# Low one-hots of eight tiles from one comparison, into a ring of sixteen, beside a key ring of five

### What is the reference?

```python
def _gcn_conv(x, W, b, src, dst, n_nodes):
    h = x @ W
    s = jnp.concatenate([src, loop]); d = jnp.concatenate([dst, loop])
    deg = jax.ops.segment_sum(ones, d, num_segments=n_nodes)
    dinv = jnp.where(deg > 0, jax.lax.rsqrt(deg), 0.0)
    norm = dinv[s] * dinv[d]
    msgs = h[s] * norm[:, None]
    return jax.ops.segment_sum(msgs, d, num_segments=n_nodes) + b

x = x + conv(relu(conv(relu(layernorm(x)), W1, b1)), W2, b2)      # the two convolutions
msg = relu(concat(h[src], edge_attr) @ W_msg + b_msg)             # the message layer
out = x + relu(layernorm(concat(h, mean(msg by dst)) @ W_upd + b_upd) * gamma + beta + h)
```

### What was edited?

The low one-hots are no longer made tile by tile with a `tensor_scalar`, but for all eight tiles of a supertile at its first tile, with one `tensor_tensor` of 128x1024 elements whose operands are the iota row repeated over the tiles (f16) and the eight keys spread along the columns (f32). The ring for them has sixteen tiles in place of eight. The ring of `key_oh` and `carry_oh` holds five tiles in place of six.

```diff
-        KR, LR = 6, 8
+        KR, LR = 5, 2 * TILES
         key_oh = sb("key_oh", [P, KR, NK], bf16)
         lo_oh = sb("lo_oh", [P, LR, P], bf16)
         carry_oh = sb("carry_oh", [P, KR, HB], bf16)
@@ tile(q, t) of VectorE
                     if T >= KR:
                         dve.wait_ge(s_built, T - KR + 1)
-                    dve.tensor_scalar(lo_oh[:, T % LR, :], iota_key[:, 0:P], lo_key[:, q, r, j:j + 1], None, ALU.is_equal)
+                    if j == 0:
+                        dve.tensor_tensor(lo_oh[:, T % LR:T % LR + TILES, :], bc_mid(iota_key[:, 0:P], TILES), bc_free(lo_key[:, q, r, :], P),
+                                          ALU.is_equal)
                     last = dve.tensor_scalar(key_oh[:, T % KR, :], iota_key[:, :], hi_key[:, q, r, j:j + 1], None, ALU.is_equal)
```

### Where does the old version spend its time?

One profiled execution on the slowest core, in us unless ns is written; L12 is line 12 of the kernel. 1 busy time (PEld: TensorE's weight loads), 2 busy tenths in 40 slices (PEclk: granted clock), 3 DMA queues, 4 the chain that ended last, 5 costly groups with the idle time before them and its releaser, 6 DMA issues.

```text
span 2285.7 us, 43850 instructions
## 1 busy us (share of the span) xinstructions
PE 1701.2 (74%) x13649; PEld 1425.9 (62%) x13649; DVE 1145.1 (50%) x4204; ACT 835.0 (37%) x2244; POOL 1426.9 (62%) x1490
## 2 busy tenths in 40 slices
PE   2996799999999487898884666676666657666664
PEld 2995567767677365666664566565665656666664
DVE  3856889888897113444342334333434433443343
ACT  1747777777787101110011222222222222222222
POOL 0000776666663077777764777777777777777775
PEclk9977899999999788999996777777787777768776
DMA  3002455464544847777756744343334433434431
GB/s 84 1 0 95 146 187 180 152 222 147 203 163 142 309 152 251 268 245 260 246 167 191 202 106 113 103 108 112 104 107 113 113 103 108 112 99 112 112 104 45
DMA packets 237239, 330.80 MB, mean 145 GB/s; under 512 B 27841, under 2 KB 202416, under 8 KB 233696
## 3 DMA queue, kind: packets, MB, share of 16 engines
q1 hardware_dynamic: 172260, 208.45, 27.2%
q0 software_dynamic: 56576, 115.96, 18.6%
q10 hardware_dynamic: 8188, 3.92, 0.7%
HBM read 249.28 MB, written 78.95 MB: 144 GB/s over the span
## 4 chain that ended last, share of the span: by engine, by line
POOL 42%; PE 24%; issue 19%; DMA 5%; DVE 5%; SPq 2%; ACT 1%; POOLq 0%; ACTq 0%; DVEq 0%
POOL gbuf L653 30%; POOL gbuf L616 11%; PE banks L1170 10%; PE banks L1159 5%; PE banks L1002 4%; DMA gbuf<-table,idx_ring 3%; PE banks L1187 2%; DMA arena<-in_src 2%; SPq L566 1%; DMA arena<-in_edge_attr 1%; PE banks L1026 1%; PE banks L1163 1%; DVE key_oh L1631 1%; DVE oh L1644 1%; DVE carry_oh L1634 0%
## 5 line engine op out<-in xcount | busy, mean ns | idle before, releaser
L653 POOL DMA_INDIRECT gbuf<-table,idx_ring x832 | 790.5, 950 | 288.7 <-issue 248.3
L616 POOL DMA_INDIRECT gbuf<-table,idx_ring x624 | 605.6, 970 | 552.5 <-ACT idx_ring L831 287.7
L1170 PE MATMUL banks<-arena 128*128 128x320 bf16 x3822 | 612.3, 303 | 6.4 <-issue 5.2
L1302 PE MATMUL banks<-oh,gbuf 128*128 128x75 f32 x1664 | 257.2, 310 | 227.7 <-ACT gbuf L952 227.4
L1170 PEld LDWEIGHTS banks<-arena 128*128 128x128 bf16 x3822 | 345.0, 99 | 126.4 <-issue 6.8
L1302 PEld LDWEIGHTS banks<-oh,gbuf 128*128 128x128 f32 x1664 | 241.2, 225 | 238.6 <-issue 238.4
L1808 DVE TENSOR_TENSOR gbuf<-banks,gbuf 128x512 f32<-128x512 f32 x208 | 141.4, 690 | 449.5 <-DMA gbuf<-table,idx_ring 408.2
L1322 PE MATMUL banks<-w_edge,arena 128*128 128x128 f32 x1664 | 280.7, 337 | 105.8 <-ACT arena L942 105.7
L1322 PEld LDWEIGHTS banks<-w_edge,arena 128*128 128x128 f32 x1664 | 259.8, 246 | 134.1 <-issue 96.1
L856 ACT ACTIVATE arena<-banks 128x300 f32 x520 | 234.9, 452 | 113.9 <-PE banks L1163 83.3
L952 ACT ACTIVATE gbuf<-gbuf 128x512 f32<-128x512 f32 x208 | 128.5, 629 | 359.0 <-DVE gbuf L1808 358.9
(11 more groups left out here) (194 smaller groups left out, 1529.5 us busy)
## 6 DMA issues: line engine op xcount, KB each, us to landing
arena<-in_edge_attr SPq DMA_DIRECT2D x104, 512.0 KB, 4.4
strips_dram<-arena SPq DMA_DIRECT2D x13, 4000.0 KB
arena<-strips_dram SPq DMA_DIRECT2D x13, 4000.0 KB, 14.5
gbuf<-table,idx_ring POOLq DMA_INDIRECT x1456, 2.6
table<-arena SPq DMA_DIRECT2D x12, 384.0 KB, 4.5
table<-split_buf SPq DMA_DIRECT2D x12, 384.0 KB
arena<-table SPq DMA_DIRECT2D x12, 384.0 KB, 6.9
dinv_bc<-dinv_dram SPq DMA_DIRECT2D x12, 256.0 KB
```

What stands on the lines that cost most here:

```text
L616: pool.indirect_dma_start(out=G_split[:, u, j, :], out_offset=None, in_=split_tables[ph], in_offset=bass.IndirectOffsetOnAxis(ap=idx_ring[ ...
L653: pool.indirect_dma_start(out=G[:, u, j, :], out_offset=None, in_=msg_table, in_offset=bass.IndirectOffsetOnAxis(ap=idx_ring[:, u, j:j + 1 ...
L1170: last = pe.matmul(bank[:, 0:WS], splits[:, h, part, :], strip[:, h, :], start=h == 0 and part == 0, stop=h == HI - 1 and part == PARTS - 1)
L1302: last = pe.matmul(banks[6 + u % 2][:, 0:W], G[:, u, j, :], oh[:, u % 2, j, :], start=j == 0, stop=j == TILES - 1)
```

### How long did it take before?

| | value |
|---|---|
| time, median of 3 runs | 2290.3 us (2286.58 to 2292.33) |
| the profiled execution, time | 2287.65 us |
| its span | 2285.7 us |
| busy of the span: PE, DVE, ACT, POOL | 74%, 50%, 37%, 62% |
| window products (L1159), first and last start | 222.5 and 738.7 us |
| low one-hots (L1630) | 520 instructions, 165.3 us, mean 318 ns |
| key one-hots (L1631) | 520 instructions, 221.3 us, mean 426 ns |
| carry one-hots (L1634) | 507 instructions, 143.4 us, mean 283 ns |
| window products (L1159, 300 columns) | 1040 matmuls, 230.1 us |
| strip products (L1170, both convolutions) | 3822 matmuls, 612.3 us |

### Faster or slower?

New time over old: 1.0026, so close to no change.

The changed kernel takes 2294.89 us (median of 13 runs, 2291.12 to 2300.59), the kernel before, run beside it, 2289.12 us (13 runs). The ratio is 1.0026 with a 95% interval of 1.0018 to 1.0035: 5.8 us slower, between 4.1 and 8.0. The profiled execution took 2294.77 us, with a span of 2292.8 us.

A forecast was written before the change was run, and what follows sets the result against it. TensorE was taken to bound most of each strip-building period, VectorE only tiles 5 to 9. About 4 us lost there over 13 periods, with little ring cost, gave +2 to +4 us: 2292 us, between 2281 and 2302.

The forecast's parts named there:

- forecast sum: First convolution's strip building: about 4 us lost over 13 periods, shorter key ring costing little; +2 to +4 us in all.
- The cost of the wide comparison: VectorE's low one-hots: one 1024-column tensor_tensor costs 1.2 us at most, near 1.15, against 1.36 us for eight small ones.
- where TensorE sets the pace: Most of the strip building's period: VectorE's saving, about 0.2 us per supertile, 13 us over 65, is mostly worth nothing there.
- The price of a period: VectorE, tiles 5 to 9: tile 8 pays 0.98 us more, four tiles save 0.68 us; 0.3 us more per period.
- The shorter key ring at no cost: Key ring of five tiles should cost little: adds at tiles 4, 20 and 32 already hold VectorE five tiles ahead.
- The rival: TensorE's starved time comes from VectorE's total load; 13 us saved come through nearly whole, near 2279 us; chance faster 0.17.

### Why the prediction held, and what it had not seen

**The main cause: the work of eight tiles stands in one lump, at a place where TensorE waits for VectorE.** At the start of a late period of 40 tiles VectorE adds TensorE's aggregate and is held up at tile 5, and TensorE then starves until tile 9. Making the low one-hots of tiles 8 to 15 at tile 8 costs VectorE 1.13 us there, and in the ninth period the chain of waits from the aggregate to tile 9 became 0.56 us longer (8.48 to 9.04 us). Three runs show that the lump makes the kernel slower, and that neither the wide instruction as such nor the rings do. With two lumps of four tiles (0.60 us each), made by the same kind of instruction, and both rings as in the change, the kernel took 2288.05 us against 2286.91 of the kernel before (ratio 1.0008, 0.9998 to 1.0017). With the eight old small comparisons put in one place, and no wide comparison at all, it took 2292.21 us (1.0026, 1.0015 to 1.0038), as slow as the change itself beside it (2292.05, 1.0022). With the key ring of five tiles alone it took 2287.02 us (0.9999). The length of a late period (seventh to twelfth strip store, a fifth of it) follows the lump: 40.40 us in the kernel before, 40.52 us with 0.60 us, 40.73 us with 1.13 us, 40.88 us with 1.30 us. It is the place that counts. The lumps of 1.13 us at later tiles cost nothing: from tile 12 to the end of the period the two kernels take the same 28.1 us. The late periods are not the whole of the 5.8 us, however. Seven of them at 0.33 us are 2.3 us; what else there is comes below.

**The forecast of 2292 us, within 0.3%, with a range of 2281 to 2302 us: right.** Measured were 2294.89 us against 2289.12 us, 5.8 us or 0.26% slower. The forecast sum of 2 to 4 us was low. That it came so near is in part luck: it charged 13 periods with a price that only the seven late ones pay, and left out a loss and a gain of 2 to 3 us each, which nearly cancel, and 3 us or more that no trace locates.

**The cost of the wide comparison: right.** It was estimated at 1.15 us from a tensor_tensor of 512 columns (0.60 us from start to start), and measured 1.13 us. Eight small comparisons in a row took 1.30 us, where 1.36 had been reckoned. So VectorE is spared some 0.2 us per supertile, and where TensorE sets the pace this brought nothing, as forecast.

**The price of a period: right in size, with one term misread.** The forecast was 0.98 us more at tile 8, less 0.68 us for four tiles (5, 6, 7 and 9) that get 0.17 us cheaper each, so 0.3 us. Tile 5 brings nothing: its key one-hot is the instruction that sits through the hold-up (2.73 us). Tile 6 got only 0.08 us cheaper (from its first one-hot to the next piece of work, 0.60 us became 0.52). Read from the timelines of both kernels, the sum is 0.97 us more at tile 8, less 0.08, 0.16 and 0.17 us at tiles 6, 7 and 9, which is the 0.56 us that the chain shows. The seven late periods grew by less, 0.33 us on average, because several of them were already longer than 40.2 us in the kernel before: from one period's first window product to the next, the eighth took 40.50 us there and 40.72 us in the changed kernel, and the ninth, in which the chain was read, 40.22 and 40.77 us.

**The shorter key ring at no cost: right.** Alone it changed nothing (0.9999, 0.9989 to 1.0008). In the changed kernel, too, five tiles cover the later lumps, by the equal 28.1 us from tile 12 on.

**What the forecast left out: GpSimd.** The sum had VectorE and TensorE in it alone and multiplied one price by 13 periods. The traces show two more terms.

The first is a loss. In the first period GpSimd's gathers pace the work, and in the changed kernel it took 41.9 and 41.6 us in two traces, against 39.3 us in the kernel before. From the first gather to the first memset, behind the sixteenth, there were 22.0 and 22.2 us in place of 20.1, and ScalarE waits for this memset at tile 20 in both kernels. With eight small comparisons these gathers took 21.0 us and the first period 39.7 us, with 512-column comparisons 21.4 and 39.9 us. So most of it comes from the 1024-column instruction, and the gathers under it are longer. The memset is only one of the ways: with it ahead of the gathers in both kernels, the first periods stayed 2.3 us apart (34.7 and 32.4 us), since TensorE then waited for the rows of the slower gathers themselves.

The second is a gain. VectorE's hold-up at tile 5 is there when a memset of GpSimd falls there. GpSimd's timeline, first of the kernel before in its fifth period, then of the changed kernel in the same one:

```profile
378.58 1.96 POOL L627 MEMSET arena<- 128x2200 bf16 x1
```

```profile
389.69 1.95 POOL L627 MEMSET arena<- 128x2200 bf16 x1
```

The one is 1.2 us behind the period's first window product, the other 7.8 us, and there TensorE is not starved: the window product of tile 9 began 6.9 us behind the period's first, in place of 8.6. The memsets of the slower GpSimd come at 1.2 us only from the seventh period on, two periods later than before. The three periods from the fourth to the sixth took 118.1 us in the changed kernel (342.68 to 460.76, first window products) and 121.4 us in the kernel before (336.54 to 457.90). Therefore the twelve later periods together are no longer than before (478.2 against 478.5 us), although seven of them are. This is read from the traces; no run moved those memsets alone. Moving the first memset ahead of the gathers took the gain away: the twelve periods behind the first became 484.6 us, and that kernel took 2291.41 us where the old kernel with the same move had 481.4 us and took 2281.52.

**What stays open.** In the two traces of the changed kernel the stage, from the first window product to the last strip store, is only 520.1 and 519.7 us long, against 517.9 us, which is 2 us of the 5 to 6 us measured. The rest is not located. The time after the last strip store was 1547.2 and 1542.6 us in the two traces, against 1545.3 us, which scatters by more than what is sought. With the eight small comparisons in one place the stage was 522.4 us long, 4.5 us more, of which 4.2 us lie in the twelve later periods; so in that kernel the lump accounts for most of the 5.3 us measured. In the change itself that share is not settled.

**The rival, that the 13 us of VectorE work saved come through nearly whole (2279 us): wrong.** TensorE's starved time comes from what VectorE does between the aggregate and tile 9, and not from its total load. The kernel with 9 us less busy time on VectorE was the slower one.

### What carries over to other kernels?

Batching small instructions of a producer saves a little at every batch (here 1.30 us became 1.13 us), but it moves work to the front of the batch. Look for the places where the consumer starves, and count what the producer does between its wait and the first item that is missing. If a batch begins there, its whole cost goes on the path, less what the items around it save, and half a batch can be worth more than a whole one: here two batches of four tiles were 4 us faster than one of eight. The price is paid only at such a place: four of the five lumps of a late period cost nothing. Also look at which other engine shares a resource with the wider instruction before counting the saving.

### What did the runs show of the hardware?

A wide tensor_tensor on VectorE, with both inputs in on-chip memory, lengthens the issue of indirect gathers on GpSimd. GpSimd's timeline of the changed kernel, and under it VectorE's at the same time:

```profile
234.72 1.94 POOL L616 DMA_INDIRECT gbuf<-table,idx_ring  x1 [0.31 <-issue]
236.97 0.95 POOL L616 DMA_INDIRECT gbuf<-table,idx_ring  x1 [0.30 <-issue]
```

```profile
234.63 1.21 DVE L1631 TENSOR_TENSOR lo_oh<-iota_key,lo_key 128x1024 bf16<-128x1024 f16 x1
```

A gather takes 0.95 us when undisturbed. The one that started inside the comparison took 1.94 us. Of the 312 gathers of the stage in the changed kernel, the 62 that began while this comparison ran took 1.26 us on average, with 1.95 us as the longest, and the others 1.02 us. In the kernel before, the 18 that began inside a tensor_tensor of over 0.55 us took 1.43 us, and the others 0.96 us. With small tensor_scalars in place of the wide comparison the mean over both convolutions was 0.984 us in place of 1.011. The Trainium skill (SBUF — State Buffer, Who interferes with whom) says that a VectorE instruction with two SBUF inputs contends with GpSimd's reads, but infers that it does not stall the making of descriptors. A gather reads its indices from SBUF, so the traces agree with the first; they don't tell whether the making of descriptors was held up too, but a gather as a whole was.

The other way round, a memset of GpSimd goes with a long tensor_scalar of VectorE:

```profile
543.43 1.95 POOL L627 MEMSET arena<- 128x2200 bf16 x1
```

The key one-hot at 542.82 us took 2.73 us in place of 0.36 and ended 0.17 us behind this memset. In the kernel before 12 of the 13 memsets of the stage have such a one-hot of 2.2 to 2.9 us beside them. By the same section of the Trainium skill a tensor_scalar in a two-port mode and a GpSimd instruction lock each other out, whichever starts first. The trace agrees that the one is held for the length of the other. It does not tell which came first, since the one-hot's record starts 0.6 us before the memset's.
